# Seven PSUM banks as one pool, given out by a nominal timetable, and the transfers of the first thirty slots spaced

### Which function is being tuned?

```python
mod = (silu(c) @ wmod).reshape(1, 6, 1, 256)          # sa, ca, ga, sb, cb, gb
h = layernorm(x) * (1 + ca) + sa
q, k, v = split(h @ W_qkv)
attn = softmax(q @ k.T / 4 + alibi_bias + causal_mask)
x = x + ga * ((attn @ v) @ W_o)
h = layernorm(x) * (1 + cb) + sb
w = top-2 of softmax(h @ G) over 8 experts
x = x + gb * sum over e of w[e] * ((silu(h @ gate[e]) * (h @ up[e])) @ down[e] + (h @ A[e]) @ B[e])
```

### What was edited?

Banks 0 to 6 become one pool and bank 7 takes the accumulator. The bank of each step is picked when the program is made: a nominal timetable of TensorE, ScalarE and VectorE is run over STEPS, and a step gets the bank that it says is free first; scans prefer two neighbours, and where they get none, VectorE reduces the two banks with an instruction each. The block of large loads that stood before the first slot is cut up and dealt over slots 5 to 30, the gathers of keys are cut into six parts a slot or more apart, and the projections of the two last tiles start some slots later.

```diff
-SCAN_PAIRS = 2
-SHARED = (4, 5, 7)
-ACC, MISC = 6, 7
+SHARED = (0, 1, 2, 3, 4, 5, 6)
+ACC, MISC = 7, 6
...
+    for k, step in LOADS:
+        by.setdefault(k, []).append(step)
...
-            steps += [("v", b, k), ("v out", b, k + 1), ("gather k", b, k)]
+            steps += [("v", b, k), ("v out", b, k + 1)]
+        steps += [("gather k", i, k + KEYS_GAP * (i + 1)) for i in range(6)]
...
-PROJECTION_AT, PROJECTION_STEP = {2: 6, 3: slots_before(4) + 2}, 2
-COLUMNS_AT = 1
+PROJECTION_AT, PROJECTION_STEP = {2: 8, 3: slots_before(4) + 8}, 2
+KEYS_GAP = 1
+LOADS = [(0, ("gather k", 1, 0)), (1, ("gather k", 1, 1)), (5, ("gather k", 1, 2)), (6, ("gather k", 1, 3)),
+         (7, ("gather k", 1, 4)), (10, ("gather k", 1, 5)), (5, ("load", 0, 0)), (11, ("load", 1, 0)), (12, ("load", 2, 0)),
+         (13, ("columns", 1, 0)), (15, ("gates", 0, 0)), (17, ("load", 3, 0)), (18, ("load", 4, 0)),
+         (19, ("load", 5, 0)), (22, ("load", 6, 0)), (23, ("load", 7, 0)), (24, ("load", 8, 0)), (30, ("load", 9, 0))]
...
-    steps += [("hop", 1, 0), ("rest", 0, 0)]
+    steps.append(("hop", 1, 0))
     scan_up_to(scans_before(1) + LEAD_IN)
-    side[0] = [("v out", 1, 0), ("gather k", 1, 0), ("v", 1, 0)] + side.get(0, [])
-    side[1] = [("v out", 1, 1), ("gather k", 1, 1), ("v", 1, 1)] + side.get(1, [])
+    for b in range(2):
+        side[b] = [("v", 1, b)] + side.get(b, [])
+        side[b + 1] = [("v out", 1, b)] + side.get(b + 1, [])
...
-            if x == 2 and turn and turn - 1 + GROUPS < TURNS:
+            if x == 4 and turn and turn - 1 + GROUPS < TURNS:
...
+EMPTIED_BY = {"tr": ("modulate", "act"), "qk": ("split", "dve"), "v": ("v out", "act"), "yq": ("y", "dve"),
+              "yT": ("yT out", "act"), "proj": ("x1", "dve"), "hT": ("hT out", "act"), "route": ("route out", "act"),
+              "gate": ("gated", "dve"), "gT": ("gT out", "act"), "down": ("out", "dve")}
+ON_PE = {"tr": 800, "qk": 1700, "v": 1000, "yq": 1000, "yT": 500, "proj": 900, "hT": 500, "route": 500, "gate": 1800,
+         "gT": 800, "down": 1400, "columns": 1600, "gates": 1000, "shift": 300, "scores": 400, "scan": 250}
+EMPTYING = {"modulate": 800, "split": 1400, "v out": 600, "y": 700, "yT out": 400, "x1": 1000, "hT out": 900,
+            "route out": 300, "gated": 900, "gT out": 500, "out": 450}
+EXP, HANDOVER, APART = 580, 250, 400
 def shared_banks():
-    users = {4: ("qk", 0, 2), 5: ("qk", 0, 3), 7: ("v", 0, 1)}
-    bank, before, k = {}, {}, 0
+    users = {0: ("tr", 0, 0), 1: ("tr", 0, 1), 2: ("qk", 0, 0), 3: ("qk", 0, 1), 4: ("qk", 0, 2), 5: ("qk", 0, 3),
+             6: ("v", 0, 0)}
+    free = {b: 0 for b in SHARED}
+    clock = {"pe": 0, "act": 0, "dve": 0}
+    bank, before, held = {}, {}, {}
+    def two_banks():
+        now = clock["pe"]
+        order = sorted((b for b in SHARED if b in free), key=lambda b: (max(free[b], now), b))
+        two = tuple(sorted(order[:2]))
+        both = [b for b in SHARED if b in free and b + 1 in free]
+        if both:
+            first = min(both, key=lambda b: (max(free[b], free[b + 1], now), free[b] + free[b + 1], b))
+            if max(free[first], free[first + 1], now) <= max(free[two[0]], free[two[1]], now) + APART:
+                two = first, first + 1
+        return two
+    def pairs_lost(b):
+        now = clock["pe"]
+        return sum(c in free and free[c] <= now for c in (b - 1, b + 1))
+    def take(key, b=None):
+        if b is None:
+            b = min((b for b in SHARED if b in free), key=lambda b: (max(free[b], clock["pe"]), pairs_lost(b), free[b], b))
+        bank[key], before[key] = b, users[b]
+        users[b] = key
+        clock["pe"] = max(clock["pe"], free.pop(b))
+        return b
+    def empty(engine, b, length):
+        clock[engine] = max(clock[engine], clock["pe"] + HANDOVER) + length
+        free[b] = clock[engine]
     for name, n, a in STEPS:
         if name == "scores":
-            keys = [(name, a[2], 0), (name, a[2] + 1, 0)]
+            pair = [take((name, a[2] + par, 0)) for par in range(2)]
+            clock["pe"] += ON_PE[name]
+            for b in pair:
+                empty("act", b, EXP)
+        elif name == "scan":
+            r = scans_before(n) + a
+            pair = [take((name, r, par), b) for par, b in enumerate(two_banks())]
+            whole = pair[1] == pair[0] + 1
+            clock["pe"] += ON_PE[name]
+            empty("dve", pair[0], (100 if whole else 250) + 2 * scan_width(n, a))
+            free[pair[1]] = free[pair[0]]
+        elif name == "mix":
+            clock["pe"] += sum(2 * w for _, _, _, w in mix_blocks(tile_of(n), *a)) + 130
         elif name == "shift":
-            keys = [(name, a, 0)]
-        elif name in FFN_PSUM and n < TAIL or name in ("tr", "qk", "v") and n or (name, n) in (("columns", 1), ("gates", 0)):
-            keys = [(name, n, a)]
-        else:
-            continue
-        for key in keys:
-            bank[key] = SHARED[k % len(SHARED)]
-            before[key] = users[bank[key]]
-            users[bank[key]] = key
-            k += 1
+            b = take((name, a, 0))
+            clock["pe"] = max(clock["pe"], clock["dve"] + HANDOVER) + ON_PE[name]
+            empty("act", b, 300)
+        elif name in ("columns", "gates"):
+            if n or name == "gates":
+                b = take((name, n, a))
+                clock["pe"] += ON_PE[name]
+                empty("dve", b, 1000)
+        elif name in EMPTIED_BY and n < TAIL and (n or name in FFN_PSUM):
+            b = take((name, n, a))
+            clock["pe"] += ON_PE[name]
+            held[EMPTIED_BY[name][0], n, a] = b
+        elif (name, n, a) in held:
+            engine = [g for s, g in EMPTIED_BY.values() if s == name][0]
+            empty(engine, held.pop((name, n, a)), EMPTYING[name])
...
-                elif name == "rest":
+                elif name == "load" and n == 0:
                     sp.wait_ge(hT_psum, CH)
-                    sp.dma_start(wmod1, wmod[:, :, 2 * DM:]).then_inc(w_mod[1], 16)
                     sp.dma_start(xin[:, 0, :, :], x_t[2]).then_inc(x_in[2], 16)
+                elif name == "load" and n in (1, 2):
+                    sp.dma_start(wmod1[:, n - 1, :], wmod[:, n - 1, 2 * DM:]).then_inc(w_mod[1], 16)
+                elif name == "load" and n == 3:
                     sp.dma_start(wo_sb[:, :, :], wo).then_inc(w_rest, 16)
+                    sp.dma_start(w_lr_sb[:, :, :], w_lr).then_inc(w_rest, 16)
+                elif name == "load" and n == 4:
                     sp.dma_start(w_down_sb[:, :, :], w_down).then_inc(w_rest, 16)
-                    sp.dma_start(w_lr_sb[:, :, :], w_lr).then_inc(w_rest, 16)
-                    sp.dma_start(w_gu_sb[:, :, :], w_gu).then_inc(w_rest, 16)
-                    for t in range(2, TILES):
-                        hop_rows(t)
+                elif name == "load" and n in (5, 6):
+                    c = n - 5
+                    sp.dma_start(w_gu_sb[:, c, :], w_gu[:, c, :]).then_inc(w_rest, 16)
+                elif name == "load" and n in (7, 8):
+                    hop_rows(n - 5)
+                elif name == "load" and n == 9:
+                    sp.wait_ge(hT_psum, 2 * CH)
+                    sp.dma_start(xin[:, 1, :, :], x_t[3]).then_inc(x_in[3], 16)
...
+                    if n == 0:
+                        half, parts, first, pairs = a // 2, range(3), 2 * a, 4 if a == 2 else 2
...
-                        for i in range(3):
+                        for i in parts:
...
+                    w, first = scan_width(n, a), BANK["scan", r, 0]
+                    if BANK["scan", r, 1] == first + 1:
+                        ins = dve.tensor_reduce(part_max[:, n % 2, :, SUBS * pr + s, c], bank[:, first:first + 2, 0:w],
+                                                AX.X, ALU.max)
+                    else:
+                        for par in range(2):
+                            ins = dve.tensor_reduce(part_max[:, n % 2, par, SUBS * pr + s, c:c + 1],
+                                                    scan_bank(r, par)[:, 0:w], AX.X, ALU.max)
+                    ins.then_inc(scan_max, 1)
...
+                if user == "scan":
+                    pe.wait_ge(scan_max, i + 1)
...
-                    if r >= SCAN_PAIRS:
-                        pe.wait_ge(scan_max, r - SCAN_PAIRS + 1)
-                    w = TILE if c < t else TOK * (s + 1)
+                    bank_free(name, r, 0)
+                    bank_free(name, r, 1)
+                    w = scan_width(n, a)
...
-                        ins = pe.matmul(bank[:, at + par, 0:w],
+                        ins = pe.matmul(scan_bank(r, par)[:, 0:w],
```

More of the change, by code:

```diff
@@ L47 @@
 SHIFT_DELAY = 2
-TAIL_GATE = (4, 5, 7, 6)
+TAIL_GATE = (4, 5, 6, 7)
 def chunks_of(t):
@@ L94, in scans_of, with scan_width @@
     return [(pr, s, c) for pr in range(2) for s in range(SUBS) for c in range(t + 1)]
+def scan_width(turn, i):
+    t = tile_of(turn)
+    pr, s, c = scans_of(turn)[i]
```

(48 more changed lines are left out.)

### What does the profiler show before the change?

One profiled execution on the slowest core, in us unless ns is written; L12 is line 12 of the kernel. 1 busy time (PEld: TensorE's weight loads), 2 busy tenths in 40 slices (PEclk: granted clock), 3 DMA queues, 4 the chain that ended last, 5 costly groups with the idle time before them and its releaser, 6 DMA issues.

```text
span 669.9 us, 13617 instructions
## 1 busy us (share of the span) xinstructions
PE 591.8 (88%) x5424; PEld 288.7 (43%) x5424; DVE 440.2 (66%) x738; ACT 360.2 (54%) x754; POOL 54.7 (8%) x85
## 2 busy tenths in 40 slices
PE   7776898848999989799999999999999999978877
PEld 4434644423454443344444444433444434433454
DVE  3582567737667777887797797676587788711145
ACT  1101243325455654367677777677676676677532
POOL 1001200001010110001001001001010010101042
PEclk8896779959999997799999999999999999999989
DMA  5899603740373001010010010010010000000000
GB/s 188 170 222 319 119 18 122 129 69 1 104 129 74 13 10 35 1 43 1 10 36 1 10 36 1 11 34 1 4 41 2 17 3 17 2 18 2 16 26 31
DMA packets 22750, 34.97 MB, mean 52 GB/s; under 512 B 3768, under 2 KB 10808, under 8 KB 22552
## 3 DMA queue, kind: packets, MB, share of 16 engines
q1 hardware_dynamic: 20780, 31.73, 19.2%
q10 hardware_dynamic: 1908, 2.38, 1.7%
HBM read 23.34 MB, written 11.80 MB: 52 GB/s over the span
## 4 chain that ended last, share of the span: by engine, by line
PE 68%; DVE 13%; ACT 8%; issue 4%; DMA 4%; POOL 1%; ACTq 0%; SPq 0%; DVEq 0%; POOLq 0%
PE bank L1013 17%; PE bank L993 15%; PE bank L966 9%; DVE part_max L778 7%; ACT probs L654 6%; PE bank L1071 4%; PE bank L923 4%; PE bank L988 4%; PE bank L1089 3%; DMA qaug<-shift_rows 2%; PE bank L962 2%; PE bank L933 2%; PE bank L1045 2%; PE bank L1061 1%; DVE stage L770 1%
## 5 line engine op out<-in xcount | busy, mean ns | idle before, releaser
L778 DVE TENSOR_REDUCE part_max<-bank 128x2 f32<-128x1024 f32 (+2 forms) x320 | 330.8, 1061 | 99.9 <-PE bank L966 96.1
L654 ACT ACTIVATE probs<-bank 128x512 f32<-128x512 f32 (+1 forms) x576 | 299.1, 572 | 167.4 <-PE bank L993 162.4
L1013 PE MATMUL bank<-probs,vt 128*17 128x256 f32 (+1 forms) x2432 | 177.6, 370 | 2.6 <-ACT yT_sb L677 2.5
L993 PE MATMUL bank<-qaug,kaug 54*128 54x512 f32 (+3 forms) x640 | 149.8, 463 | 21.5 <-DMA qaug<-shift_rows 8.9
L966 PE MATMUL bank<-kaug,qaug 52*128 52x512 f32 (+3 forms) x640 | 134.7, 419 | 8.7 <-DVE part_max L778 8.2
L993 PEld LDWEIGHTS bank<-qaug,kaug 54*128 54x128 f32 x640 | 66.1, 192 | 92.2 <-ACT probs L654 36.3
L1013 PEld LDWEIGHTS bank<-probs,vt 128*17 128x17 f32 x2432 | 42.5, 96 | 78.7 <-issue 55.1
L966 PEld LDWEIGHTS bank<-kaug,qaug 52*128 52x128 f32 x640 | 66.5, 197 | 16.8 <-DVE part_max L778 14.7
L988 PE MATMUL bank<-halves_sb 64*128 64x128 bf16 x512 | 38.5, 228 | 19.0 <-DMA qaug<-shift_rows 5.6
L962 PE MATMUL bank<-halves_sb 64*128 64x128 bf16 x512 | 39.9, 234 | 7.1 <-DVE part_max L778 6.3
L988 PEld LDWEIGHTS bank<-halves_sb 64*128 64x128 bf16 x512 | 16.7, 97 | 59.4 <-ACT probs L654 21.9
(11 more groups left out here) (123 smaller groups left out, 410.1 us busy)
## 6 DMA issues: line engine op xcount, KB each, us to landing
qk_parts<-stage SPq DMA_DIRECT2D x16, 512.0 KB, 3.1
kaug<-qk_parts SPq DMA_DIRECT2D x42, 128.0 KB, 7.0
qaug<-qk_parts SPq DMA_DIRECT2D x72, 64.0 KB
work_sb<-x SPq DMA_DIRECT2D x14, 128.0 KB, 2.3
out<-work_sb SPq DMA_DIRECT2D x14, 128.0 KB, 1.7
xin<-x SPq DMA_DIRECT2D x3, 512.0 KB, 11.6
vt<-wmod SPq DMA_DIRECT2D x1, 1024.0 KB, 10.8
wqkv_sb<-wqkv SPq DMA_DIRECT2D x1, 768.0 KB, 7.8
```

Source lines behind the costliest of these rows:

```text
L654: act.activation(probs[:, at + par, 0:w], bank[:, BANK["scores", m + par, 0], 0:w], ACT.Exp, scale=SCALE).then_inc(exp_done, 1)
L778: dve.tensor_reduce(part_max[:, n % 2, :, SUBS * pr + s, c], bank[:, at:at + 2, 0:w], AX.X, ALU.max).then_inc(scan_max, 1)
L993: ins = pe.matmul(bank[:, BANK[name, m + par, 0], col:col + w], kaug[rows, 2 * g + pr, TOK * kb:TOK * (kb + 1)], qaug[rows, 2 * g + pr, TO ...
L1013: ins = pe.matmul(bank[32 * hh:32 * hh + VC, ACC, query:query + w], vt[:, kb, GROUP * g + hh, :], probs[:, GROUP * (chunk % RING_CHUNKS) + ...
```

### How long did it take before?

| | |
|---|---|
| median of 3 executions | 675.86 us (674.4 to 679.51) |
| the profiled execution | 671.65 us |
| its span in the profile | 669.9 us |
| TensorE busy | 591.8 us (88%), granted clock 0.944 in the mean |
| VectorE busy | 440.2 us (66%) |
| ScalarE busy | 360.2 us (54%) |
| GpSimd busy | 54.7 us (8%) |
| the chain that ended last | PE 68%, DVE 13%, ACT 8%, issue 4%, DMA 4% |

### Faster or slower?

New time over old: 0.9729, so faster.

| | before | after |
|---|---|---|
| median | 676.04 us (672.53 to 679.51, 6 executions) | 659.75 us (652.85 to 665.46, 6 executions) |
| the profiled execution | 671.65 us | 659.96 us |

The ratio is 0.9729, with a 95% interval from 0.9675 to 0.9784: faster by 2.7%. It is taken from fast executions alone and so isn't the quotient of the medians: two of the six after the change, 663.35 and 665.46 us, lie over 1.5% above the fastest and don't count in it. The two profiled executions are 11.7 us apart, the medians 16.3; so what is read from two traces alone accounts for less than the whole. Most of that difference is the kernel before: its profiled execution, 671.65 us, was faster than any of the six.

The account below looks back on a forecast made before the run. The prediction took TensorE to bound the kernel, busy 591.8 us of a 669.9 us span. Its terms, 10 + 4 + 3 + 5 = 22 us off the median of 675.86, gave 654 us, range 640 to 669 us.

Parts of the forecast that it names:

- TensorE bounds the kernel, so only its waits can go.: Whole kernel: TensorE busy 591.8 of 669.9 us; only its waiting time and the low clock after long waits can go.
- 4 us left of the 14.5 for the shift rows, so 10 us less.: Before 150 us: TensorE's two waits for the small shift-row transfer, 5.6 and 8.9 us, shrink once the loads are dealt out.
- Some 4 us less at the full clock.: Behind both shift-row waits: work taking 5.33 and 5.78 us at clocks 0.58 and 0.50 takes some 4 us less.
- 3 us less of the scan mask's waits for reductions in the first 150 us.: First 150 us: the scan mask's 4.6 us wait for an older scan's reduction falls by 3 us with seven banks.
- 5 us less in the middle: Long middle: pooled banks soften scores' 7.2 us waits for exponentials and scans' 6.0 us for reductions, 5 us less.
- It ends on the other side if the timetable is off.: Whole kernel: banks read late cost 0.1 us at some 300 places, 30 us, giving 684 us; slower by over 1%: 0.06.

### Why the total came near though steps of it failed

The prediction was 654 us, 22 less; the measured median is 659.75, 16.3 less. The direction and the range held. The main cause of the gain is the banks, seven shared by all steps where scans had four and the rest three: with the banks alone changed and every transfer in its old slot the kernel took 658.18 us, a ratio to the kernel before of 0.9715, against 0.9729 for the whole change. The new slots alone, on the old banks, made it slower, 685.72 us and 1.0114; with seven banks they neither gained nor cost anything that shows.

- **"TensorE bounds the kernel, so only its waits can go."** This held: it is busy 590.1 us, where it was 591.8, and the span fell.
- **"4 us left of the 14.5 for the shift rows, so 10 us less."** (The shift rows are the row maxima that a small transfer carries into `qaug`, and TensorE stands for it.) This failed; it measured 16.0 us after, and 15.0 with the new banks and the loads in their old slots. The step took it that loads dealt over the slots no longer meet the small transfer, and that the transfer engines are full during both old waits. In the longer one, 135.3 to 144.2 us, that holds for its start only: their share was 1.13 from 136 to 138 us, 0.49 from 140 to 142 and 0.14 after that; what held this transfer to its end is not shown. In the new kernel the loads were moved from one busy moment to others: the second shift rows, which had not been waited for, now cost 4.8 us. And the late load of gate weights held GpSimd, GpSimd held ScalarE for 6.9 us, and ScalarE sent the rows of turn 4 (of turns 0 to 15) only at 139 us. With that order of GpSimd mended the third wait fell from 6.7 to 2.3 us and the kernel took 653.74 us, a ratio of 0.9666. With SyncE's next transfers held back until the rows of turns 0, 1 and 4 had landed the three waits fell to 5.0 us, and the ratio was 0.9618 (652.91 us, with the kernel before at 678.69 beside it); but a load of tokens then came late, and one wait of TensorE for a reduction grew from 1.7 to 7.6 us. So the 10 us were there in these waits, spacing didn't take them, and holding back gave some of them back elsewhere.
- **"Some 4 us less at the full clock."** The rows that it names give 2.2 + 2.9 = 5.1 us by its own working. It fell with the step before it: the granted clock behind the waits is 0.55 and 0.50, where it was 0.58 and 0.50, and its mean over the span 0.946 against 0.944. The clock is low in these stretches, where TensorE has just stood, and it still stands there.
- **"3 us less of the scan mask's waits for reductions in the first 150 us."** The size was right, 2.7 us: these rows went from 4.6 to 1.9 us, but the same masks now wait 3.3 us for the copy of shift rows and 2.4 us for exponentials, and by the start of turn 7 the new kernel stood 4.9 us behind in the traces. So it is not shown that any of it reached the time.
- **"5 us less in the middle" for more banks.** The mechanism was right and the size was not. The two last turns alone gave 8.0 us in the trace, and turns 8 to 15 together 11.3 us, of which 9.0 are idle time of TensorE (19.0 to 10.0 us) and 2.3 its busy time, whose ends are modelled. The term was sized from two rows, 7.2 us of waits for exponentials and 6.0 for reductions. Other rows carried waits for the same banks (the scores' mask waited 3.1 us more for exponentials), and of the first row nearly all went, 7.2 to 0.7 us, not a part. Where pairs of scores follow each other in the last turn, one came every 1.31 us with three banks and every 0.98 with seven. With the seven banks opened for the end of the old kernel alone, those two turns were 5.9 us shorter in the trace; the ratio, 0.9753, says more than these turns explain.
- **"It ends on the other side if the timetable is off."** It did not end there, but the doubt was sound: with plain rotation over the same seven banks the kernel took 650.93 us, a ratio of 0.9618. The timetable costs about 1.1% against rotation; part of it is in turns 8 to 13, 267.3 us against 262.9.

So the 14 us forecast for the start (10 of waits and 4 of the clock) did not come, the banks gave about 18 us (676.43 to 658.18 with the banks alone) where 8 were forecast, and the two errors nearly cancelled. That the total came near is luck in this sense: the half of the change that was to bring the larger part brought nothing.

The medians lie 16.3 us apart and the two profiled executions 11.7. The profiled execution of the kernel before, 671.65 us at a mean granted clock of 0.944, lies 4.4 us under its median, the other 0.2 us above its own. Not settled: how much of the banks' 18 us lies where, since the traces show 11.3 us from turn 8 to turn 15 and 1.7 behind it; whether the number of banks or their sharing does it while scans run; and what sets the clock of turn 7. That was 0.83 before, 1.00 after, and 0.70 with the new slots on the old banks, with waits of 5.8, 6.5 and 5.3 us for banks in the turn.

### What carries over to other kernels?

When one engine fills PSUM and two drain it, let all steps share the free banks, in plain rotation before any planned order; the Trainium skill (Perfetto Trace Analysis, Matmuls) asks that independent groups of matmuls rotate through different banks so that draining one overlaps the next, and the trace agrees: from three banks to seven, a pair of scores in the last turn went from 1.31 to 0.98 us. Guard a small transfer that an engine waits for by holding back the bulk transfers around it (16.0 to 5.0 us of waits here), and look at what the held transfers then make late (7.6 us here, not 1.7). Follow a late load through every engine that works in order before it is moved.

### What was not expected of the hardware?

A transfer of 8 KB, one of two that carry a set of shift rows, took 7.5 us from issue to landing at 140 us, while the transfer engines had a share of 0.86 and moved 128 GB/s (140 to 150 us). With SyncE's transfers held back TensorE's wait for it was 1.4 us and not 6.7. The granted clock of one and the same turn was 1.00 in one kernel and 0.70 in another, with waits of 6.5 and 5.3 us inside it, so the waits of that turn alone don't tell its clock.
